# A ViT layer on one core, with and without identity matmuls between TensorE's real work in the middle stages

**Profile.** One profiled execution on the slowest core, in us unless ns is written; L12 is line 12 of the kernel. 1 busy time (PEld: TensorE's weight loads), 2 busy tenths in 40 slices (PEclk: granted clock), 3 DMA queues, 4 the chain that ended last, 5 costly groups with the idle time before them and its releaser, 6 DMA issues.

```text
span 169.0 us, 3232 instructions
## 1 busy us (share of the span) xinstructions
PE 134.8 (80%) x1028; PEld 120.9 (72%) x1028; DVE 133.2 (79%) x281; ACT 89.3 (53%) x263; POOL 90.1 (53%) x81
## 2 busy tenths in 40 slices
PE   5997989984699759687899999868686977854950
PEld 5995756783599747576799899767585967743840
DVE  4147954887679995966698879999999999999454
ACT  1451442795901454648556998375675647445340
POOL 8923401299953423943543237767474767757331
PEclk9999999999559965999969999999999999999555
DMA  5999639509990000000003336060333311000002
GB/s 148 248 270 247 155 103 331 191 29 333 315 286 36 4 0 4 2 0 0 0 11 118 126 125 249 13 241 0 134 115 124 125 60 64 0 0 0 0 0 72
DMA packets 11273, 18.07 MB, mean 107 GB/s; under 512 B 2343, under 2 KB 7358, under 8 KB 11070
## 3 DMA queue, kind: packets, MB, share of 16 engines
q1 hardware_dynamic: 10514, 17.46, 32.2%
q10 hardware_dynamic: 396, 0.36, 0.9%
q0 software_dynamic: 352, 0.12, 0.4%
HBM read 9.22 MB, written 0.30 MB: 56 GB/s over the span
## 4 chain that ended last, share of the span: by engine, by line
DVE 41%; PE 27%; issue 12%; ACT 10%; DMA 5%; DVEq 2%; SPq 1%; POOL 1%; ACTq 0%; POOLq 0%
DVE hs L1249 8%; PE PS L677 8%; PE PS L529 6%; DMA wsh<-in_L_tok_conv_w_dram 5%; DVE f_s L1300 5%; PE PS L477 4%; DVE f_s L1298 4%; DVE ysum L1288 3%; DVE diag L1062 2%; PE PS L557 2%; PE PS L749 1%; DVE os L1224 1%; PE PS L691 1%; PE PS L547 1%; ACT rel L928 1%
## 5 line engine op out<-in xcount | busy, mean ns | idle before, releaser
L677 PE MATMUL PS<-hs,slot_w 128*128 128x296 f32 x192 | 33.1, 310 | 13.3 <-DVE ysum L1288 7.5
L677 PEld LDWEIGHTS PS<-hs,slot_w 128*128 128x128 f32 x192 | 28.1, 193 | 16.0 <-issue 7.6
L436 POOL TENSOR_TENSOR hs<-rel,hs 128x592 fp32r<-128x592 f32 x15 | 21.8, 1456 | 30.6 <-DVE hs L1249 30.6
L677 PE MATMUL PS<-X3p,slot_w 128*128 128x296 f32 x192 | 32.6, 314 | 1.8 <-DVE X3p L1241 0.8
L677 PEld LDWEIGHTS PS<-X3p,slot_w 128*128 128x128 f32 x192 | 28.7, 199 | 2.7 <-DVE X3p L1241 1.3
L928 ACT ACTIVATE rel<-PS,b1s 128x592 f32<-128x592 f32 x32 | 23.8, 764 | 7.9 <-PE PS L677 7.3
L477 PE MATMUL PS<-cst 128*128 128x128 f32 x188 | 26.7, 301 | 0.0
L477 PEld LDWEIGHTS PS<-cst 128*128 128x128 f32 x188 | 24.8, 212 | 0.5 <-DVE A L1203 0.2
L1249 DVE CAST hs<-rel 128x592 fp32r<-128x592 f32 x32 | 20.5, 639 | 1.9 <-ACT rel L928 1.3
L1252 DVE TENSOR_TENSOR hs<-rel,hs 128x592 fp32r<-128x592 f32 x17 | 20.6, 1214 | 0.6
L945 ACT ACTIVATE z<-PS,frw 128x128 f32<-128x128 f32 x35 | 9.8, 372 | 14.9 <-DVE frw L1306 14.9
(11 more groups left out here) (184 smaller groups left out, 239.5 us busy)
## 6 DMA issues: line engine op xcount, KB each, us to landing
slot_w<-parts SPq DMA_DIRECT2D x16, 512.0 KB, 3.0
raw<-in_L_ffn_w_dram SPq DMA_DIRECT2D x8, 256.0 KB, 3.9
xin<-in_x_dram SPq DMA_DIRECT2D x2, 864.0 KB, 9.4
wsh<-in_L_tok_conv_w_dram SPq DMA_DIRECT2D x6, 192.0 KB, 10.6
raw<-in_L_ffn_w_dram SPq DMA_DIRECT2D x1, 1024.0 KB, 9.1
wsh<-in_L_tok_conv_w_dram SPq DMA_DIRECT2D x4, 168.0 KB, 10.3
gbc<-in_L_ffn_gamma_dram SPq DMA_DIRECT2D x1, 512.0 KB
out_dram<-acc SPq DMA_DIRECT2D x2, 128.0 KB, 1.9
```

The lines of the kernel that those rows point to most:

```text
L436: nc.gpsimd.tensor_tensor(hs[:, 1, f, :], rel[:, f, :], hs[:, 0, f, :].bitcast(F32), ALU.subtract).then_inc(lo_pool, 1)
L677: mm = nc.tensor.matmul(PS[:, bank + n, 0:TOK // 2], w[i], x[j][:, n * TOK // 2:(n + 1) * TOK // 2], start=start and k == 0, stop=stop and ...
```

**Timings so far.**

| | before |
|---|---|
| runs | 169.32 us median (167.96 to 170.97) |
| profiled execution, own time | 170.87 us |
| its span | 169.0 us |
| TensorE matmul busy | 134.8 us (80%) |
| VectorE busy | 133.2 us (79%) |
| ScalarE, GpSimd busy | 89.3 us, 90.1 us |
| `stay_awake` with the identity (L477) | 188 matmul records, 26.7 us busy |
| granted clock 30 to 40, 40 to 44, 44 to 48, 48 to 52 us | 1.00, 0.89, 0.50, 0.76 |
| granted clock 52 to 60, 60 to 64, 64 to 68, 68 to 84, 84 to 88 us | 1.00, 0.52, 0.63, 1.00, 0.57 |
| TensorE matmul busy, 52 to 56 and 56 to 60 us | 4.00 and 2.14 us |
| VectorE busy, 100 to 120 and 120 to 140 us | 19.25 and 19.29 us |
| 18 QKV matmuls (L588) | from 49.89, 2.45 us |
| `squares(3, 0)` (L547), on the chain | from 74.33, 1.02 us |
| dummies behind the projection, on the chain | from 73.89, 0.45 us |

**Task.**

```python
h = tok(x)                                  # 5 shifted images -> 16x16 patches -> 128 channels, layernorm, dense
h = concatenate([cls_tok, h], axis=1)       # 16 images x 37 tokens = 592 tokens x 128
h = h + attn(layernorm(h))
h = h + ffn(layernorm(h))

def attn(x):                                # 8 heads of 16; spike(x) = floor(clip(x, 0, 4) + 0.5)
    qkv = spike(x) @ Wqkv.T
    qkv = (qkv - mean over tokens) * rsqrt(var + eps) * gamma + beta
    q, k, v = spike(...)                    # per head
    out = spike(spike(q @ k.T) @ v * hd ** -0.5)
    return out @ Wproj.T + bproj

def ffn(x):                                 # 8 experts, 128 -> 512 -> 128, top 2 by router
    for e in range(8):
        y = layernorm(x + relu(x @ w1[e] + b1[e]) @ w2[e] + b2[e])
        out += gate[e] * y
```

**Change tried.** All `stay_awake` calls from the first layernorm's spread to the second layernorm's are taken out; the two calls before the convolution stay. That is 3+9+6+8+26+4+2+2+8+2+6 = 76 identity matmuls. Nothing else is touched.

```diff
             pe.wait_ge(small_sb, 5)
-            stay_awake(3, 7)
             spread(1, 4)
-            stay_awake(9, 7)
 
             squares(2, 6)
-            stay_awake(6, 7)
             spread(2, 4)
-            stay_awake(8, 7)
 
             pe.wait_ge(wpart_ok, 3)
...
-            stay_awake(26, 4)
             pe.wait_ge(spike_ok, 3)
             pe.wait_ge(pre_ok, 2)
             for pr in range(EARLY):
...
             mm.then_inc(sc_ps, 1)
-            stay_awake(4, 5)
 
             pe.wait_ge(spike_ok, 7)
             for pr in range(PAIRS):
...
             pe.wait_ge(sc_sb, 2)
-            stay_awake(2, 3)
 
             for rnd in range(2):
-                if rnd:
-                    stay_awake(2, 3)
                 pe.wait_ge(vt_sb, rnd + 1)
...
-            stay_awake(8, 4)
             for which, bank in ((4, 6), (3, 4)):
...
-            stay_awake(2, 1)
             squares(3, 0)
-            stay_awake(6, 1)
             spread(3, 2)
```

**Predicted.** Up to the first expert a chain through VectorE, ScalarE and TensorE bounds the kernel, then VectorE. 2.9 us given back against 4.9 us lost to half clock: net +2.0 us, 171.3 us, range 168.0 to 174.8 us.

**After the run.** Change in run time: +1.6%.

| | before | after |
|---|---|---|
| runs, median (range) | 169.53 us (167.96 to 171.34), 10 runs | 172.18 us (170.72 to 173.55), 10 runs |
| ratio of after to before | | 1.0155, interval 1.011 to 1.020 |
| profiled execution, own time; span | 170.87 us; 169.0 us | 171.74 us; 169.8 us |
| TensorE matmul busy | 134.8 us | 120.5 us |

The kernel became slower by 1.55%, or 2.65 us by the medians, although TensorE does 14 us less work. Repeated executions of one and the same kernel lie 2.1 to 6.9 us apart here.

A forecast was written before the change was run, and what follows sets the result against it.

The forecast's parts named there:

- Time given back at attention: Dummies around the V transposes take 3.2 us; VectorE takes the attention output after 65.31 instead of 67.1: 1.8 us back.
- Time given back before QKV: Dummies before QKV end at 50.07 us, first half of xs is there at about 49.3: 0.7 us back.
- QKV at half clock: The first 12 QKV matmuls take 3.0 us instead of 1.6 at half clock: +1.2 us.
- The second squares: Squares of the normalization before QKV, at half clock: +0.5 us.
- Projection and squares: After attention, 1.31 us and 1.0 before; half clock adds +1.5 us with the waits between.
- the dummies behind the projection: Identity matmuls after the projection, whose removal gives back 0.45 us.
- The last spread: Spread before the first expert, 1.38 us before; half clock adds +1.1 us, partly under VectorE's diagonals.
- The first expert's start: TensorE cold for some 6 us instead of the 4 that are cold already: +0.6 us.
- The experts behind it: Experts after the first one's start: bound by VectorE (busy 19.3 of 20 us), keep their pace.
- The way to the other side: Clock returns in 60 to 66 us or VectorE waits hide slower matmuls: 167.0 us; faster by over 2%: 0.08.

**Why the prediction was right, and where a term of it was not.**

The forecast was 171.3 us, slower by 2.0 us but most likely within 2%. Measured were 172.18 us, slower by 2.65 us or 1.55% (1.1 to 2.0%). The sign and the size were right, and so was the main place of the loss, the half clock from the projection to the last spread. Some terms were not, and their errors cancelled.

The main cause: without the dummies from the projection on, TensorE's granted clock is 0.50 instead of 1.00 while the projection, the squares and the last spread run, and these stand on the path that ends last. The 12 projection matmuls take 3.14 us instead of 1.68, the 10 squares 2.13 instead of 1.17, the 10 spread matmuls 2.50 instead of 1.38. These stages, from VectorE's first read of the attention output to ScalarE's work on the normalized tokens, became 3.28 us longer and QKV 1.33 us, against 1.89 us given back at attention. With only the 16 calls before the projection, the last squares and the last spread kept, the same stages took 3.04 us less than with all 76 out. That kernel took 168.32 us, at 0.9959 of the kernel before (0.9898 to 1.002), where the full removal is at 1.0155 and, once more, 1.0174. Of the 3.9 us by which its profiled execution was faster than that of the full removal, 1.59 us lie in the experts, where the clock happened to fall later, and nothing shows them to be the calls' work.

Point by point:

- Time given back at attention. The forecast had 1.8 us for the dummies around the V transposes, and not their full 3.2 us, because VectorE's clipping of the scores ends later. It measured 1.89 us, and again 1.89 with these eight calls alone taken out (8.15 us for the stage instead of 10.04). These eight ran mostly at half clock and ahead of real work. The Trainium skill, page "TensorE: Matmul & The Clock Gate", section "Why this matters for your kernels", advises against long idle gaps between bursts of matmuls. The trace agrees for the calls before the projection, without which TensorE idles 4.81 us and the projection runs at half clock; the eight here filled no such gap, as without them TensorE idles only 0.16, 0.77 and 0.23 us.
- Time given back before QKV. 0.7 us were forecast, from the end of the dummies at 50.07 us and the first half of xs at about 49.3. Only 0.18 us came. The chain of waits has the dummies until 50.07 us, but the first QKV matmul had started at 49.89, so 0.18 us of the 0.7 was never there. From the end of the spread VectorE needed 2.89 us to the first half of xs (the spikes that QKV reads) instead of about 2.6 (its two clips 1.88 us instead of 1.61), and TensorE started 0.14 us after that. The distance from a buffer's date to an engine's end had been read as a gain, and the date moved.
- QKV at half clock: forecast +1.2, measured +1.33 us, and with the 52 dummies before the scores put back alone the stage was at 7.18 us again.
- The second squares (of the layernorm before QKV): forecast +0.5. They took 1.27 us in the profiled execution, so the term was 0 there, and 2.29 in another execution of the same code, where the stage up to QKV was 0.68 us longer. In a third execution, of a kernel with the same code up to that point, they took 1.71 us and the stage was no longer (12.56 us). So 0.5 lies inside what was seen, and is no property of the code.
- Projection and squares: forecast +1.5 less 0.45 for the dummies behind the projection, so 1.05 us. Measured +2.16, twice as much. Nine projection matmuls were on the chain before, because VectorE gave the second half of os (the spikes that the projection reads) late (2.44 us for the pair); afterwards the pair took 1.59 us and all twelve stood on the chain. Against the kernel that kept the 16 late calls and also had all twelve there, the projection cost 1.46 us more and the squares 0.96, less 0.45 of dummies: 1.97 us, nothing of it hidden behind waits.
- The last spread: forecast +1.1, measured +1.12 us.
- The first expert's start: forecast +0.6, measured -0.65 us, and here the step itself failed, not only its size. The whole term was put on the clock. But the kernel before had full clock in this stage too (its clock fell at about 84 us, behind the logits' matmuls, which take 1.18 us in both), and what changed was a wait on VectorE: its pair of subtractions took 1.11 us instead of 2.08, TensorE no longer waited 0.78 us for it, and from ScalarE's first part of X3p (the tokens as the experts read them) to the logits' matmuls it was 2.74 us instead of 3.67. Before, GpSimd worked beside the pair throughout, and after only in its first 0.42 us; whether that made the difference was not tested. The half clock was also expected to last longer: it ended at about 82 us. The clock can cost time in this stage: in the kernel that lacked only the eight attention calls it fell at about 79.2 us, and the stage took 6.16 us.
- The experts behind it keep their pace, as forecast: 84.33 us from the logits to the end, against 84.66. Over eight executions of kernels that issue the same instructions there, this stretch took 82.74 to 85.25 us.

The errors of +1.1 us (projection and squares), +0.5 (before QKV), -0.5 (second squares) and -1.25 (first expert) nearly cancel, so that the total came out so close is luck. The stages add up to +1.89 us in the profiled pair, and the rest of the 2.65 us between the medians is not placed. What stays open is how the distribution of times comes about. Executions of one kernel differ by 2.1 to 6.9 us, mostly by more than the change does, and single traces explain their own execution only. The clock is not all of it: two executions of the kernel before with the same mean clock of 0.933 took 165.41 and 171.37 us. With the eight calls before the projection as the only ones kept, four runs gave 168.1 to 173.9 us, so whether that kernel is faster than the full removal in the median wasn't settled.

The way to the other side was given as 167.0 us with all of the 2.9 us kept; 169.3 less 2.9 is 166.4. Neither of its conditions came: the clock stayed at 0.50 from 60 to about 82 us, and the slower matmuls were not hidden behind waits on VectorE.

**What to carry to other kernels.**

A dummy matmul is judged by two readings: what ends last behind it, and which clock the next real matmuls get. One that stands in idle time ahead of a run of dependent TensorE stages pays for itself (here 16 calls for 3.0 us in the traced executions; three of ten executions of that kernel took 171.5 to 172.0 us all the same), and one that delays real work at half clock costs its whole duration up to the next engine's limit (here 8 calls for 1.9 us). Before removing a whole set, remove it by groups: the two effects had opposite signs and hid each other.

**What the runs showed of the hardware.**

- The clock can rise at very different times behind the same work. From the scores on, the kernel with all dummies out and the one that kept only the 52 before the scores issue the same matmuls. In the first the projection, squares and spread took 3.14, 2.13 and 2.50 us, in the second 3.14, 1.33 and 1.85. The Trainium skill, page "TensorE: Matmul & The Clock Gate", section "What's actually happening", says that the window of the monitor behind the clock runs freely and does not start again with the kernel; by that rule such differences are expected, and the two traces agree with it without proving it.
- With an idle gap of 1.78 us behind a projection and squares at full clock, nearly all of the spread ran at half clock (2.40 us), in an execution where TensorE had come to full clock at about 69.7 us and lost it at about 76.5. With the gap filled by six calls, and two more before the squares, the same spread took 1.38 us and the clock held until about 82.7 us. That the gap is the cause is argued from these two executions.
- The clock can also fall in the middle of dense work. In the kernel before TensorE was busy all of 82 to 88 us, after waits of 0.57 and 0.78 us between 78.9 and 81.5, and its clock fell at about 84.
- Where the clock falls near the end of the kernel is worth more than a microsecond: ten matmuls there take 1.38 us in two of the eight traces and 2.50 in the other six, and the stretch from the logits to the end was 82.74 and 83.10 us in those two and 84.04 to 85.25 in the others.
- Half clock makes the projection 1.9 times as long (140 to 262 ns a matmul), and just as much the squares, which have one moving column each (1.02 to 1.94 us on the chain for ten), so short matmuls are no safer from it than wide ones.
